# Bias attention on one core: eight steps of one tile per pair of heads, or five steps of one or two tiles

### What does this kernel compute?

```python
def _L0_attn_b_ref(x, Wq, Wk, Wv, Wo, bo, rel_pos_bias):
    q = (x @ Wq).reshape(B, T, H, dh).transpose(0, 2, 1, 3)
    k = (x @ Wk).reshape(B, T, H, dh).transpose(0, 2, 1, 3)
    v = (x @ Wv).reshape(B, T, H, dh).transpose(0, 2, 1, 3)
    logits = jnp.einsum('bhqd,bhkd->bhqk', q, k)
    causal = jnp.where(j > i, -jnp.inf, 0.0)
    logits = logits + causal[None, None] + _pos_bias(rel_pos_bias, T)[None]
    logits = logits / dh
    probs = jax.nn.softmax(logits, axis=-1)
    out = jnp.einsum('bhqk,bhkd->bhqd', probs, v)
    return out.transpose(0, 2, 1, 3).reshape(B, T, H * dh) @ Wo + bo
```

### What does the change do?

- The order of the tiles becomes 7, 6, 0, 5, 1, 4, 2, 3, in five steps: (7), (6, 0), (5, 1), (4, 2), (3). A step has the scores of the next step's tiles (up to 1024 columns of each head together), at most one weighted sum, up to three jobs, and the transposes of its own tiles.
- The weighted sums go by two neighbouring tiles (7 and 6, then 0 and 1, 4 and 5, 2 and 3): 256 query columns to a matmul, and 128 for the last block of keys. There are four in a pair instead of eight; those of 7 and 6 stand in the third step, those of 0 and 1 in the fourth, the other two in the first and second of the next pair.
- Transposes and jobs share a ring of three PSUM banks; 22 pieces of transposes per pair take the place of 24, 12 emptied by VectorE and 10 by ScalarE.
- The scores wait in two buffers of a step each instead of four of a tile each. The projection of q is multiplied by -1/64 and the bias rows likewise, so that a minimum gives the exponential's bias directly; VectorE's small multiplication after each maximum is gone. One reciprocal serves both heads of a tile.
- TensorE runs the pairs straight, with no loop. The copy of the batch's input and its DMA are gone.

```diff
-ORDER = [7, 0, 6, 1, 5, 2, 4, 3]
-SLOTS = 4
-GROUP = 4
-GROUPS = [-(-(qt + 1) // GROUP) for qt in ORDER]
-GROUPS_BEFORE = [2 * sum(GROUPS[:t]) for t in range(NQ + 1)]
+ORDER = [7, 6, 0, 5, 1, 4, 2, 3]
+STEP_TILES = [(0,), (1, 2), (3, 4), (5, 6), (7,)]
+GROUPS = len(STEP_TILES)
+STEP_OF = [g for g, tiles in enumerate(STEP_TILES) for t in tiles]
+LO_OF = [0 if t == STEP_TILES[STEP_OF[t]][0] else (ORDER[STEP_TILES[STEP_OF[t]][0]] + 1) * P for t in range(NQ)]
+DUOS = [3, 0, 2, 1]
+SUMS_AT = {2: 0, 3: 1}
+OLD_SUMS_AT = {0: 2, 1: 3}
 JOBS = 6
-
-
-JOB_AT = {0: 0, 1: 1, 3: 2, 5: 3, 7: 4, 9: JOBS, 11: 5, 13: JOBS + 1}
+OUT = JOBS
+JOBS_AT = [(1,), (2,), (), (OUT, 3, 4), (0, 5, OUT + 1)]
+EXPS_FIRST = [2, 1, 3, 2, 0]
+FIRST_JOB, LAST_JOB = 1, 5
+
+
+def chunks_of(t):
+
+    n = ORDER[t] + 1
+    if n <= 2:
+        return [[(h, b) for h in range(2) for b in range(n)]]
+    if n <= 4:
+        return [[(h, b) for b in range(n)] for h in range(2)]
+    cut = -(-n // 2)
+    return [[(h, b) for b in part] for h in range(2) for part in (range(cut), range(cut, n))]
+
+
+CHUNKS = [[(t, blocks) for t in tiles for blocks in chunks_of(t)] for tiles in STEP_TILES]
+CHUNKS_BEFORE = [sum(len(c) for c in CHUNKS[:g]) for g in range(GROUPS + 1)]
+
+
+def on_vector(c):
+    s = max(g for g in range(GROUPS) if CHUNKS_BEFORE[g] <= c)
+    return (c - CHUNKS_BEFORE[s]) % 2 == 1 or c - CHUNKS_BEFORE[s] == 4 < 5 == len(CHUNKS[s])
...
-        sc = cut(0, SLOTS * 2 * T).rearrange("p (s h k) -> p s h k", s=SLOTS, h=2)
-        oT = [cut((SLOTS * 2 + i) * T, T) for i in range(2)]
-        v = [sb("pair_v0", [P, NQ, P]), cut((SLOTS * 2 + 2) * T, T).rearrange("p (n d) -> p n d", n=NQ)]
+        sc = [cut(i * 2 * T, 2 * T).rearrange("p (h k) -> p h k", h=2) for i in range(2)]
+        oT = [cut((4 + i) * T, T) for i in range(2)]
+        v = [sb("pair_v0", [P, NQ, P]), cut(6 * T, T).rearrange("p (n d) -> p n d", n=NQ)]
+        as_duo = lambda ap, n: ap.rearrange("p (h n j q) -> p h n j q", h=2, n=n, j=2)
+        pT = [as_duo(sb(f"probsT{d}", [P, 2 * (2 * d + 2) * 2 * P])[:, :], 2 * d + 2) for d in range(3)] + [as_duo(cut(7 * T, 4 * T), NQ)]
         band = [sb(f"band{i}", [P, 2, T]) for i in range(2)]
-        pT = [sb(f"probsT{i}", [P, 2, NQ, P]) for i in range(2)]
-        mx = sb("b_max", [P, SLOTS, 2])
-        mneg = sb("b_neg_max", [P, SLOTS, 2])
-        den = sb("b_den", [P, SLOTS, 2])
-        rden = sb("b_rden", [P, SLOTS, 2])
...
-        psT = [g.ps[:, 2 * T:2 * T + CH], g.ps[:, 2 * T + CH:3 * T]]
-        psO = g.ps[:, 3 * T:3 * T + CH]
-        psJ = g.ps[:, 3 * T + CH:4 * T]
-
-
-        psF = psT + [psO]
+        psR = [g.ps[:, 2 * T + k * CH:2 * T + (k + 1) * CH] for k in range(3)]
+        psO = g.ps[:, 3 * T + CH:4 * T]
+        psY = [psR[2], psO]
...
+            def divide(i, par, t):
+
+                slot, k, lo, w = where(par, t)
+                wait_alone(pool, rden_done, i * NQ + (t + 1), g.seen_pool)
                 for h in range(2):
+                    p = sc[slot][:, h, lo:lo + w]
+                    pool.tensor_scalar(p, p, rden[:, slot, k, h:h + 1], 1.0, ALU.mult, ALU.mult).then_inc(norm_done, 1)

             def body(i, par, first, ahead):
+                for s in range(GROUPS):
+                    if s + 1 < GROUPS:
+                        for t in STEP_TILES[s + 1]:
+                            divide(i, par, t)
+                    elif ahead:
+                        divide(i + 1, 1 - par, 0)
...
+            def evac(i, s, at, src):
+                t, blocks = CHUNKS[s][at]
+                duo, j = divmod(ORDER[t], 2)
+                (h0, b0), (h1, b1) = blocks[0], blocks[-1]
+                act.wait_ge(t_done, i * NCH + (CHUNKS_BEFORE[s] + at + 1))
+                if not (isinstance(i, int) and i == 0):
+                    act.wait_ge(pv_done, i * 4 + (DUOS.index(duo) - 3))
+                dst = pT[duo][:, h0:h1 + 1, b0:b1 + 1, j, :]
+                act.copy(dst, src[:, 0:len(blocks) * P].rearrange("p (h n q) -> p h n q", h=h1 - h0 + 1, q=P)).then_inc(act_out, 1)

             def body(i, par, first, ahead):
+                for s in range(GROUPS):
+                    nxt = [(i, par, t, h) for t in STEP_TILES[s + 1] for h in range(2)] if s + 1 < GROUPS else [(i + 1, 1 - par, 0, h) for h in range(2)] if ahead else []
+                    jobs = [k for k in JOBS_AT[s] if k < JOBS and ahead]
+                    for tile in nxt[:EXPS_FIRST[s]]:
+                        exponent(*tile)
+                    for k in jobs:
+                        job_out(k, jobs_before(i) + number_of(k, first, ahead), ring(i, "job", k, first, ahead)[0], qk[1 - par], v[1 - par])
+                    for at in range(len(CHUNKS[s])):
+                        if not on_vector(CHUNKS_BEFORE[s] + at):
+                            evac(i, s, at, ring(i, "chunk", CHUNKS_BEFORE[s] + at, first, ahead)[0])
+                        if EXPS_FIRST[s] + at < len(nxt):
+                            exponent(*nxt[EXPS_FIRST[s] + at])
...
-            def maximum(n, t, h, par):
-                w = (ORDER[t % NQ] + 1) * P
-                slot = t % SLOTS
-                wait_alone(dve, s_done, n + 1, g.seen_dve)
-                dve.tensor_tensor_reduce(out=sc[:, slot, h, 0:w], in0=psS[h][:, 0:w], in1=band[par][:, h, T - w:T],
-                                         scale=1.0, scalar=LOW, op0=ALU.add, op1=ALU.max,
-                                         accum_out=mx[:, slot, h:h + 1]).then_inc(max_done, 1)
-                dve.wait_ge(max_done, n + 1)
-                dve.tensor_scalar(mneg[:, slot, h:h + 1], mx[:, slot, h:h + 1], -1.0 / HD_B, None, ALU.mult).then_inc(neg_done, 1)
...
+            def maximum(i, par, t, h):
+                slot, k, lo, w = where(par, t)
+                wait_alone(dve, s_done, i * TILES2 + (2 * STEP_TILES[STEP_OF[t]][-1] + 2), g.seen_dve)
+                dve.tensor_tensor_reduce(out=sc[slot][:, h, lo:lo + w], in0=psS[h][:, lo:lo + w], in1=band[par][:, h, T - w:T],
+                                         scale=1.0, scalar=-LOW, op0=ALU.add, op1=ALU.min,
+                                         accum_out=mneg[:, slot, k, h:h + 1]).then_inc(max_done, 1)
+
+            def reciprocal(i, par, t):
+                slot, k, lo, w = where(par, t)
+                dve.wait_ge(exp_done, i * TILES2 + (2 * t + 2))
+                dve.reciprocal(rden[:, slot, k, :], den[:, slot, k, :]).then_inc(rden_done, 1)
...
+            def o_evac(i, par, o):
+
+                dve.wait_ge(pv_done, i * 4 + (o + 1))
+                at = DUOS[o] * 2 * P
+                dve.tensor_copy(oT[par][:, at:at + 2 * P], psO[:, (o % 2) * 2 * P:(o % 2 + 1) * 2 * P]).then_inc(o_out, 1)

             def body(i, par, first, ahead):
+                for s in range(GROUPS):
+                    if s + 1 < GROUPS:
+                        for t in STEP_TILES[s + 1]:
+                            for h in range(2):
+                                maximum(i, par, t, h)
+                    elif ahead:
+                        dve.wait_ge(band_loaded[1 - par], bands(i + 1))
                         for h in range(2):
+                            maximum(i + 1, 1 - par, 0, h)
+                    for t in STEP_TILES[s][1:]:
+                        reciprocal(i, par, t)
+                    if s in SUMS_AT:
+                        o_evac(i, par, SUMS_AT[s])
+                    elif s in OLD_SUMS_AT and not first:
+                        o_evac(i - 1, 1 - par, OLD_SUMS_AT[s])
+                    for at in range(len(CHUNKS[s])):
+                        for k in JOBS_AT[s]:
+                            if at == 0 and k >= JOBS and not first:
+                                y_out(i - 1, k - JOBS, jobs_before(i) + number_of(k, first, ahead), ring(i, "job", k, first, ahead)[0])
+                        if on_vector(CHUNKS_BEFORE[s] + at):
+                            evac(i, s, at, ring(i, "chunk", CHUNKS_BEFORE[s] + at, first, ahead)[0])
+                    if s + 1 < GROUPS:
+                        reciprocal(i, par, STEP_TILES[s + 1][0])
+                    elif ahead:
+                        reciprocal(i + 1, 1 - par, 0)
+                    if s + 1 == GROUPS and not ahead:
                         front_vector_stream(dve, g, f, True)
...
+            def scores(par, tiles):
+
+                for t in tiles:
+                    slot, k, at, w = where(par, t)
+                    qt = ORDER[t]
+                    for lo in range(0, w, CH):
+                        hi = min(w, lo + CH)
+                        for h in range(2):
+                            rows = slice(h * HD_B, (h + 1) * HD_B)
+                            ins = pe.matmul(psS[h][:, at + lo:at + hi], qk[par][rows, 0, qt * P:(qt + 1) * P], qk[par][rows, 1, lo:hi], start=True, stop=True)
+                            if hi == w:
+                                ins.then_inc(s_done, 1)
+
+            def transposed(i, par, s, at, dst):
```

(177 more changed lines are left out.)

173 lines of the change are left out of this document (56 added, 117 removed).

### What did one profiled run look like?

One profiled execution on the slowest core, in us unless ns is written; L12 is line 12 of the kernel. 1 busy time (PEld: TensorE's weight loads), 2 busy tenths in 40 slices (PEclk: granted clock), 3 DMA queues, 4 the chain that ended last, 5 costly groups with the idle time before them and its releaser, 6 DMA issues. The chain is left out here.

```text
span 1864.4 us, 41477 instructions
## 1 busy us (share of the span) xinstructions
PE 1763.0 (95%) x13884; PEld 1005.7 (54%) x13945; DVE 1322.1 (71%) x3905; ACT 1149.9 (62%) x2671; POOL 611.8 (33%) x955
## 2 busy tenths in 40 slices
PE   6689999999988899999999999999999999999988
PEld 3333333333334466666666666666666666666643
DVE  6888888888727767667666666666666666666754
ACT  5448887878863456656666666666666666666522
POOL 6612322332232233333333333333333333333311
PEclk9779999999999999999999999999999999999999
DMA  4501111111110200100100100100100100100011
GB/s 124 156 2 45 44 33 39 46 40 30 27 38 35 72 22 24 46 23 23 45 23 23 45 23 23 45 23 23 45 23 23 45 23 23 45 23 23 31 40 40
DMA packets 61863, 71.17 MB, mean 38 GB/s; under 512 B 8098, under 2 KB 50882, under 8 KB 61734
## 3 DMA queue, kind: packets, MB, share of 16 engines
q1 hardware_dynamic: 61318, 68.49, 11.9%
q10 hardware_dynamic: 416, 1.25, 0.3%
HBM read 36.84 MB, written 11.56 MB: 26 GB/s over the span
## 5 line engine op out<-in xcount | busy, mean ns | idle before, releaser
L1473 POOL TENSOR_SCALAR room<-room,b_rden 128x768 f32<-128x768 f32 (+7 forms) x512 | 375.1, 745 | 747.3 <-DVE b_rden L1561 743.7
L1553 DVE CUSTOM_DVE_ANT_0 room<-ps,band 128x768 f32<-128x768 f32 (+7 forms) x512 | 386.8, 755 | 185.7 <-PE ps L1663 133.0
L1505 ACT ACTIVATE room<-room,b_neg_max 128x768 f32<-128x768 f32 (+7 forms) x512 | 398.6, 778 | 66.9 <-DVE b_neg_max L1557 61.9
L723 DVE TENSOR_REDUCE row_max<-ps 128x1 f32<-128x512 f32 (+2 forms) x576 | 361.2, 682 | 58.7 <-PE ps L783 55.5
L1516 ACT COPY probsT<-ps 128x512 f32<-128x512 f32 (+3 forms) x384 | 203.6, 530 | 277.5 <-PE ps L1674 277.3
L1674 PEld LDWEIGHTS ps<-identf,room 128*128 128x128 f32 x2304 | 262.4, 141 | 198.3 <-issue 118.6
L685 ACT ACTIVATE probs<-ps 128x512 f32<-128x512 f32 (+3 forms) x768 | 321.0, 508 | 66.3 <-PE ps L805 63.4
L1674 PE MATMUL ps<-identf,room 128*128 128x128 f32 x2304 | 351.2, 279 | 2.6 <-ACT probsT L1516 2.0
L1663 PE MATMUL ps<-pair_qk 64*128 64x512 f32 (+3 forms) x1536 | 319.1, 520 | 4.2 <-DVE b_max L1553 4.1
L783 PE MATMUL ps<-stack 64*128 64x128 bf16 (+2 forms) x1280 | 182.6, 274 | 35.6 <-DVE row_max L723 18.4
L1571 DVE COPY probsT<-ps 128x512 f32<-128x512 f32 (+3 forms) x384 | 187.9, 489 | 17.1 <-PE ps L1674 16.6
(11 more groups left out here) (175 smaller groups left out, 1700.7 us busy)
## 6 DMA issues: line engine op xcount, KB each, us to landing
batch_xT<-x_normT SPq DMA_DIRECT2D x33, 512.0 KB, 3.0
band<-bias_rows_dram SPq DMA_DIRECT2D x64, 128.0 KB, 2.1
stack<-qk_parts_dram SPq DMA_DIRECT2D x64, 96.0 KB
qk_parts_dram<-room SPq DMA_DIRECT2D x6, 768.0 KB, 4.6
stack<-qk_parts_dram SPq DMA_DIRECT2D x64, 64.0 KB
bias_rows_dram<-bias_rows_once_dram SPq DMA_DIRECT2D x16, 192.0 KB, 3.7
w_pair<-L_attn_b_Wq SPq DMA_DIRECT2D x33, 64.0 KB, 1.9
w_pair<-L_attn_b_Wk SPq DMA_DIRECT2D x33, 64.0 KB, 1.9
```

The costliest lines, as they stand in the source:

```text
L723: dve.reduce_max(dst, src, AX.X).then_inc(p1_max, 1)
L1473: pool.tensor_scalar(p, p, rden[:, t % SLOTS, h:h + 1], 1.0, ALU.mult, ALU.mult).then_inc(norm_done, 1)
L1505: act.activation(p, p, ACT.Exp, bias=mneg[:, t % SLOTS, h:h + 1], scale=1.0 / HD_B, accum_out=den[:, t % SLOTS, h:h + 1]).then_inc(exp_don ...
L1553: dve.tensor_tensor_reduce(out=sc[:, slot, h, 0:w], in0=psS[h][:, 0:w], in1=band[par][:, h, T - w:T], scale=1.0, scalar=LOW, op0=ALU.add, ...
```

### How long did it take before?

| what | value |
| --- | --- |
| time, median of 3 (lowest to highest) | 1864.84 us (1864.72 to 1866.23) |
| the profiled execution: its own time | 1866.11 us |
| the profiled execution: span | 1864.4 us |
| TensorE matmul (PE) busy | 1763.0 us, 95% |
| TensorE weight load (PEld) busy | 1005.7 us, 54% |
| VectorE (DVE) busy | 1322.1 us, 71% |
| ScalarE (ACT) busy | 1149.9 us, 62% |
| GpSimd (POOL) busy | 611.8 us, 33% |
| granted TensorE clock, mean | 0.983 |

### What was expected?

TensorE was taken to bound the bias attention. Per pair, savings of 1.2 us (sums), 0.75 (scores) and 1.0 (bank waits), less 0.4 for new waits, were summed to 2.5 us, 80 us in all: 1785 us, range 1745 to 1828.

### What happened to the run time?

The kernel now needs 1.3% less time.

| what | before | after |
| --- | --- | --- |
| time, median | 1865.53 us | 1843.07 us |
| ratio, 95% interval | | 0.9873 (0.9861 to 0.9886) |
| span of the profiled execution | 1864.4 us | 1841.0 us |
| PE, PEld busy | 1763.0, 1005.7 us | 1747.0, 939.3 us |
| DVE, ACT, POOL busy | 1322.1, 1149.9, 611.8 us | 1239.4, 1115.0, 613.9 us |

The kernel is 22 us faster, where 80 us were forecast. All of it lies in the bias attention. By the two timelines its first scores start at 644.07 us before and 644.08 after; the feed-forward layer behind it starts at 1777.29 us before and at 1753.96 after, 23.3 us earlier.

What follows compares the result with a forecast made beforehand.

Steps and rivals of the forecast that it cites:

- TensorE bounds the stage: Bias attention: TensorE is the limit, busy 179.98 of 180 us, with VectorE busy only 123 us.
- VectorE's saved multiplications are off the path: Bias attention: 16 small multiplications of 154 ns a pair leave VectorE, off the path, shortening the chain behind the maxima.
- The streamed columns stay and the fixed cost of groups goes: TensorE, per pair: same columns; four weighted sums fewer save 1.2 us, three groups of scores fewer save 0.75 us.
- Three banks take away 1.0 us of waits a pair: TensorE's waits for banks ScalarE has not emptied, 2.0 us a pair: three banks should take away half, 1.0 us.
- Straight code: TensorE's pairs without a loop: may save a little at each wait; no size given.
- A loss of 0.4 us to new waits: Bias attention, per pair: 0.4 us set against the savings, since the scores are now one step ahead only.
- The feared side: Chain behind the scores makes five steps last 7.3 us instead of some 6.5: pair 36.5 us, kernel about 1907; slower 0.07.

### Why the gain was 22 us and not 80

"Holds" means the time from the start of a group of matmuls on TensorE to the start of the next group. A step is one of the five (before, eight) parts of a pair; a job is a projection for the next pair or half of the last pair's output product.

**The cause of the gain: seven fewer groups of scores and weighted sums.** TensorE streams as many columns as before, by estimate some 29.9 us of a pair. On top of them each group of scores costs about 0.21 us and each weighted sum about 0.18 us. The change has three groups of scores and four sums fewer in a pair, and their holds fell by 0.60 and 0.76 us, 1.36 us together, 43 us in 32 pairs. With the merged sums computed tile by tile again, in the same place, the sums held only 0.08 us a pair more and the kernel took 1846.9 us (0.9888 of the kernel before, against 0.9873): it is not the number or the width of the matmuls. With the scores of two steps split around a job, the scores held 0.49 us a pair more, 0.245 us a split, with the same matmuls.

All scores use 64 rows of the array and all sums 64 columns, everything else 128 by 128. The Trainium skill, "TensorEngine Tiling (Array Packing)", Key Properties, says "Mode switching requires drain": to change how the array is divided, and not only which part works, empties TensorE. This case agrees, with about 0.2 us for a group that is left and entered again. The starts of the single matmuls show that the cost hangs on the change of shape, and not on the end of a group. Where no wait is listed, the last transpose of a group starts 0.109 us before a job that follows it, in all but one place of a pair (0.171), and 0.202 us before a sum or scores. An output product or a projection of q or k that follows another job holds 0.86 us; right behind a sum or scores it holds 0.96 us, with the extra 0.10 us between its two matmuls. So a change costs about 0.10 us when the old shape is left and 0.05 to 0.11 us more behind the first matmuls of the new one. A pair had 24 such changes and has 14 now. Whether a stay of the same shape with an unsatisfied wait would cost as much was not measured.

**Where the rest went: 0.58 us a pair given back.** Transposes hold TensorE 0.37 us longer, the projections of q and k 0.11 and the output product 0.10: 1.36 - 0.58 is the 0.78 us measured, 25 us in 32 pairs against 23.3 us by the timelines. The 0.21 us of the jobs are changes of shape again: one output product and two projections that stood behind transposes before now stand right behind a sum. They hold 0.96 us each; before they held 0.86, but for one projection that held 0.96 already.

The transposes hide a larger loss. By estimate from the same starts (0.109 us a transpose, 0.093 us more ahead of another shape, 0.056 us more behind one), 0.38 us a pair of their hold were pauses before the change and 1.36 us are now: 0.98 us more, of which fewer changes of shape took back 0.61. The sum by this estimate is -1.36 - 0.61 + 0.21 + 0.98 = -0.78 us. All jobs and transposes share three banks now, and up to sixteen transposes follow each other. ScalarE, which empties the banks of the six projections and of ten of the 22 pieces of transposes, has exponentials ahead of the copies in its program, and the traces show it run them first. In the first step the copy of a job stood behind an exponential of 896 columns that ended at 1201.29 us, and the third piece of transposes waited for it. With that copy put one exponential earlier the transposes of this step held 1.91 us instead of 2.19 and the kernel took 1834.1 us; with every exponential cut to half its columns (and no causal mask) the same step fell by the same 0.28 us and the kernel took 1834.8 us. So this wait is 0.28 of the 0.98 us. When jobs were put between the pieces of transposes it became worse, 1872.0 us, as more copies fell behind exponentials. The other pauses did not move with ScalarE's load and are not settled. The largest, 0.60 us, stand in the step of tiles 4 and 2, whose transposes hold 2.43 us for 1.71 us of columns: its pieces are of two and three blocks, 0.2 to 0.3 us of transposes each, against copies of 0.42 to 0.59 us, and three jobs stand right ahead of them. That is read from the timeline, not tried.

**The prediction, point by point.**

- TensorE bounds the stage, and VectorE's saved multiplications are off the path: right. VectorE's busy time fell by 83 us in all and shows nowhere in TensorE's ledger; TensorE is busy 894 of 900 us after. The time of a pair was 34.99 us, not 35.2.
- The streamed columns stay and the fixed cost of groups goes: right in mechanism, too large in size. The prediction took 0.30 us for a sum from two groups, of 24 and 12 matmuls, and 0.25 us for a group of scores, 1.95 us together; measured were 0.19 and 0.20 us, 1.36 us together, 0.6 us a pair or 19 us less. Twelve matmuls held 0.88 us, 0.07 us over the line through the other lengths (4 hold 0.37 us, 32 hold 1.90 us), most likely because the scores behind them waited for VectorE's maximum (below); with the merged sums taken apart, twelve matmuls ahead of a job held 0.81 us. A line through two points puts such a deviation wholly into the fixed part. For the scores the prediction did not keep to its own rate: 32 times 128 columns at 0.048 us are 1.54 us, not 1.6 to 1.7, which would have left 0.38 us fixed.

```profile
1208.46 0.88 PE L1687 MATMUL ps<-probsT,room 128*64 128x128 f32 x12
...
1209.34 0.30 PEld L1663 LDWEIGHTS ps<-pair_qk 64*128 64x128 f32 x4 [0.24 <-DVE b_max L1553]
```

- Three banks take away 1.0 us of waits a pair: this is the step that failed. The waits listed for the weight loads did fall by 1.0 us, from 2.0 to 1.0, and the transposes' hold rose from 9.35 to 9.72 us. These waits overlap with matmuls still under way: where 2.0 us were listed before, all pauses in the transposes were 0.38 us by the estimate above, so there was no 1.0 us to save. Before the change the five transposes of one head of a tile, ahead of which no such wait stood, held TensorE 0.60 us, and the five of the other head, with a wait of 0.53 us listed, 0.73 (kernel before, start us and us):

```profile
1206.87 1.02 PE L1651 MATMUL ps<-room,wo_pair 128*128 128x512 f32 x2
...
1207.60 0.74 PEld L1674 LDWEIGHTS ps<-identf,room 128*128 128x128 f32 x5 [0.53 <-ACT probsT L1516]
...
1207.73 0.80 PE L1674 MATMUL ps<-identf,room 128*128 128x128 f32 x5
```

With the kernel before run straight on TensorE, the 2.0 us a pair listed for ScalarE's copies vanished from the list, and a pair changed by 0.09 us. Also, the third bank was no additional one: the jobs had a bank to themselves before, and now take from the same three.

- Straight code, TensorE's program without its loop over the pairs, "may save a little": right; alone it gave 0.2% (ratio 0.9978), 3 to 4 us.
- A loss of 0.4 us to new waits because the scores lead by one step only: waits did come, by the estimate above 0.98 us of them in the transposes, but the 0.28 us of them that the runs explain came from a bank emptied late. No wait of the transposes for the division is in the list of the kernel after. The feared side, a chain from scores to division that makes each step 7.3 us long, did not come: a pair takes 34.21 us, 6.8 us a step.

In sum, 1.95 + 1.0 - 0.4 was forecast, and 1.36 - 0.58 came. The measured 1843 us lies above the range from 1745 to 1828 us.

### What carries over to other kernels?

Make a ledger of the busiest engine by the starts of its groups, over a whole period, before any term of the sum is put down. It shows what a group costs beyond its columns, and it takes all lengths into the fit instead of two. A wait listed for weight loads does not say what TensorE loses: of 0.53 us listed before the change at most 0.13 us were lost, while of 0.33 us listed after it 0.28 us could be won back. Only the starts of the matmuls tell. Where groups of 64-row or 64-column matmuls alternate with full ones, join groups of one shape; and when work is bunched, look at what the engine that empties the banks has in front of each copy, since one exponential of 1 us ahead of a copy was worth 9 us here.

### What did the hardware show that was not expected?

A change of the array's shape costs in both directions: at a granted clock of 1.00 the next group starts about 0.10 us late, whether whole-array transposes give way to a sum or scores (0.202 us from the last transpose instead of 0.109) or a sum gives way to a job (0.20 us from the last matmuls instead of 0.10). Behind the first matmuls of the new shape another 0.05 us go by in sums and transposes and 0.10 to 0.11 us in scores and jobs. A group of a halved shape so costs 0.16 to 0.22 us in all, while 64 more matmuls in a pair, 80 to 144 of the same shape and the same columns, cost 0.08 us. The weighted sums' matmuls go in pairs, one on each half of the array's columns, 0.007 us apart, and a pair of 128 columns each takes 0.109 us.
